# Layer 0's output reassociated, and the front of a two-layer graph kernel in another order

**Profile.** The page is one execution under the profiler, slowest core; times in us unless marked ns, Lnnn a source line. Parts: engine busy times, 40 slices in busy tenths (PEclk is TensorE's granted clock), DMA queues, the critical chain, the costliest instruction groups (busy, mean ns, idle before and its releaser), DMA issues.

```text
span 243.1 us, 4717 instructions; the slowest of 8 cores (237.3 to 243.1 us)
## 1 busy us (share of the span) xinstructions
PE 226.0 (93%) x1774; PEld 167.0 (69%) x1774; DVE 184.2 (76%) x322; ACT 159.9 (66%) x277; POOL 74.0 (30%) x91
## 2 busy tenths in 40 slices
PE   3797999998799999889999999999999999999992
PEld 1596888986499898566666666666666666657771
DVE  0627996379944766999789879788898878986864
ACT  2634777055590133999888988889889887886710
POOL 9000495067350660006031031050130310362262
PEclk9999999999889999999999999999999999999999
DMA  6999970000014414872011010010110110001012
GB/s 130 238 255 312 290 149 13 3 0 0 0 46 97 105 28 106 185 180 56 7 38 29 0 51 16 14 50 8 27 38 4 40 28 0 3 0 46 0 46 86
DMA packets 14501, 16.55 MB, mean 68 GB/s; under 512 B 2960, under 2 KB 11152, under 8 KB 14480
## 3 DMA queue, kind: packets, MB, share of 16 engines
q1 hardware_dynamic: 14480, 16.26, 25.9%
HBM read 8.39 MB, written 1.05 MB: 39 GB/s over the span
## 4 chain that ended last, share of the span: by engine, by line
PE 73%; DVE 7%; POOL 5%; DMA 4%; ACT 3%; SPq 3%; issue 2%; POOLq 0%; DVEq 0%
PE PS L704 25%; PE PS L544 15%; PE PS L718 13%; PE PS L692 12%; DMA bkc<-in_L_gnn_bk 4%; POOL QO L440 4%; PE PS L642 4%; PE PS L738 2%; DVE rel L1012 2%; ACT nr L909 1%; DVE rf L1020 1%; SPq L367 1%; SPq L365 1%; PE PS L603 1%; DVE w L999 1%
## 5 line engine op out<-in xcount | busy, mean ns | idle before, releaser
L1111 DVE CUSTOM_DVE_ANT_0 nr<-PS,negmask 128x1024 f32<-128x1024 f32 x64 | 77.9, 1218 | 6.6 <-PE PS L692 5.0
L909 ACT ACTIVATE nr<-nr,least 128x1024 f32<-128x1024 f32 x64 | 73.4, 1147 | 2.8 <-DVE least L1111 2.6
L704 PEld LDWEIGHTS PS<-ident,nr 128*128 128x128 f32 x512 | 54.8, 141 | 28.0 <-issue 24.3
L704 PE MATMUL PS<-ident,nr 128*128 128x128 f32 x512 | 70.1, 279 | 1.8 <-ACT pt L939 1.1
L939 ACT ACTIVATE pt<-PS 128x512 f32<-128x512 f32 x64 | 38.0, 594 | 16.5 <-PE PS L704 15.8
L1196 DVE COPY pt<-PS 128x512 f32<-128x512 f32 x56 | 38.6, 690 | 8.9 <-PE PS L704 8.3
L692 PE MATMUL PS<-KS,QS 128*128 128x512 f32 x128 | 45.1, 433 | 0.0
L478 POOL TENSOR_TENSOR rrow<-rowsum,minus 128x8 f32<-128x8 f32 (+1 forms) x8 | 12.5, 1562 | 89.6 <-ACT nr L909 89.6
L718 PE MATMUL PS<-pt,vs 128*32 128x256 f32 x448 | 35.2, 390 | 0.0
L544 PE MATMUL PS<-v0h,rel 128*128 128x256 f32 x128 | 24.2, 286 | 0.0
L867 ACT ACTIVATE rel<-rf 128x512 fp32r<-128x512 f32 x16 | 10.1, 630 | 20.8 <-DVE rf L1020 20.8
(11 more groups left out here) (101 smaller groups left out, 262.1 us busy)
## 6 DMA issues: line engine op xcount, KB each, us to landing
negmask<-in_adj SPq DMA_DIRECT2D x4, 1024.0 KB, 15.3
KS<-k SPq DMA_DIRECT2D x16, 128.0 KB
KS<-k SPq DMA_DIRECT2D x24, 64.0 KB, 2.0
QS<-QO SPq DMA_DIRECT2D x48, 32.0 KB, 1.8
xTin<-in_xT SPq DMA_DIRECT2D x4, 256.0 KB, 6.0
xs<-in_x SPq DMA_DIRECT2D x1, 1024.0 KB, 20.5
QS<-qlo SPq DMA_DIRECT2D x24, 32.0 KB, 1.9
out<-x SPq DMA_DIRECT2D x3, 256.0 KB, 2.2
```

The costliest lines, as they stand in the source:

```text
L704: last = nc.tensor.transpose(PS[:, 4 + k, i * P:(i + 1) * P], nr[:, u % NRING, t * P:(t + 1) * P], ident[:])
L909: act.activation(nr[:, u % NRING], nr[:, u % NRING], ACT.Exp, bias=least[:, u:u + 1], scale=-1.0, accum_out=rowsum[:, u:u + 1]).then_inc(p ...
L1111: v.tensor_tensor_reduce(out=nr[:, u % NRING], in0=PS[:, k:k + 2].rearrange("p k n -> p (k n)"), in1=negmask[:, q0 // P + qi], scale=1.0, ...
```

**Timings so far.**

| What | us |
|---|---|
| median of 2 runs (244.02 to 245.32) | 244.67 |
| the profiled execution's own time | 245.24 |
| span of its slowest core, core 6 | 243.1 |
| spans of its eight cores | 237.3 to 243.1 |
| TensorE busy | 226.0 (93%) |
| VectorE busy | 184.2 (76%) |
| ScalarE busy | 159.9 (66%) |
| GpSimd busy | 74.0 (30%) |

**Reference program.**

```python
def layer0(x, adjacency, Wq, Wk, Wv):
    q = einsum('bnd,ed->bne', x, Wq)
    k = einsum('bnd,ed->bne', x, Wk)
    v = einsum('bnd,ed->bne', x, Wv)
    rel = adjacency.T[None, :, :] * einsum('bnd,bmd->bnm', q, k)
    rel = rel / norm(rel, axis=2, keepdims=True)
    return einsum('bnm,bmd->bnd', rel, v)

def layer1(x, adj, ...):
    q, k, v = (x @ W + b, in 8 heads of 32)
    scores = q k^T / sqrt(32) + (1 - adj) * -1e9
    return (softmax(scores) v) @ Wo + bo

x = layernorm(x + layer0(x, adj, ...))
x = layernorm(x + layer1(x, adj, ...))
```

**Patch.**

- Layer 0's output is made as (rel^T x) Wv^T. The product z = x^T rel (256 by 512 for a half) is summed over the eight rel tiles in two PSUM banks that are no part of the ring; z is then split and multiplied with Wv^T into the four output tiles. v0 is no longer made; x is split instead.
- A rel tile is used by its z step as soon as it is split, so the rel tiles live in a ring of four instead of eight places.
- TensorE's order is a list: z of one tile alternates with rel of a later tile, the first half's last z steps, norms and outputs lie between the second half's rel tiles, and the second half's outputs lie between the projections. The key and query projections of the first half are all before the first score. VectorE and ScalarE follow the same order.
- Wq and Wk are loaded whole, x^T in two loads instead of four, x in two halves, the first half of adj in four parts.

```diff
-TURN_AT = 6
 PARTS = 3
 NRING = 3
-ADJ = 2
-PAIRS = T // 2
+ADJ = (4, 2)
+XPARTS = 4
 SQ = 4
 RF = 4
+RELS = 4
+LEAD = 3
 ADDS = T - 1
 POOL_TILES = {0: 2, 2: 4}
 OUR_TILES = {2: 2, 3: 3, 4: 4}
+def front_order():
+    order = [("G", 0, m) for m in range(C)]
+    order += [("rel", 0, m) for m in range(LEAD)]
+    for m in range(T - LEAD):
+        order += [("z", 0, m), ("rel", 0, m + LEAD)]
+    order += [("G", 1, m) for m in range(C)]
+    order += [("z", 0, T - 3), ("rel", 1, 0), ("z", 0, T - 2), ("rel", 1, 1), ("z", 0, T - 1)]
+    order += [("rel", 1, 2), ("nsq", 0), ("rel", 1, 3)]
+    order += [("out", 0, t) for t in range(TH)]
+    order += [("z", 1, 0), ("rel", 1, 4), ("z", 1, 1), ("rel", 1, 5), ("z", 1, 2), ("rel", 1, 6), ("z", 1, 3)]
+    order += [("rel", 1, 7), ("z", 1, 4)]
+    order += [("x1T", 0, c) for c in range(C)]
+    order += [("z", 1, m) for m in range(5, T)]
+    order += [("qk", 0, 0), ("nsq", 1)]
+    order += [("out", 1, t) for t in range(TH)]
+    order += [("qk", 0, 1), ("qk", 0, 2), ("v1", 0, 0), ("v1", 0, 1)]
+    order += [("x1T", 1, c) for c in range(C)]
+    order += [("qk", 0, 3)]
+    order += [("qk", 1, 0), ("qk", 1, 1), ("v1", 1, 0), ("v1", 1, 1)]
+    order += [("qk", 1, 2)]
+    return order
+FRONT = front_order()
+LATE = {("qk", 1, 3): COLS}
...
-    jobs = [("v0", p) for p in range(T // 4)]
-    jobs += [("G", 0, m) for m in range(C)]
-    jobs += [("v0", p) for p in range(T // 4, T // 2)]
-    jobs += [("rel", 0, m) for m in range(T)]
-    jobs += [("G", 1, m) for m in range(C)]
-    jobs += [("out", 0, t) for t in range(TH)]
-    jobs += [("rel", 1, m) for m in range(TURN_AT)]
-    jobs += [("x1T", 0, c) for c in range(C)]
-    jobs += [("rel", 1, m) for m in range(TURN_AT, T)]
-    jobs += [("qk", 0, 0), ("qk", 0, 1)]
-    jobs += [("out", 1, t) for t in range(TH)]
-    jobs += [("qk", 0, 2), ("v1", 0, 0)]
-    jobs += [("x1T", 1, c) for c in range(C)]
-    jobs += [("v1", 0, 1)]
-    jobs += [("qk", 1, 0), ("qk", 1, 1), ("v1", 1, 0), ("v1", 1, 1)]
-    jobs += [("qk", 1, 2), ("qk", 0, 3), ("qk", 1, 3)]
-    return jobs
+    return [name for name in FRONT if name[0] != "z"] + list(LATE)
...
-        vs, v0h = overlay(T * D, [("vs", [P, T, D], F32)], [("v0h", [P, T, D], F32R)])
+        vs, xh = overlay(T * D, [("vs", [P, T, D], F32)], [("xh", [P, T, D], F32R)])
...
-        pt, nr, rel, xT, v0l, k1, G, _, x1Tb = overlay(
+        pt, nr, rel, xl, w0, _, xT, w1in, _, k1, G, _, x1Tb, _, z = overlay(
             2 * HPG * T * GQ + NRING * N,
             [("pt", [P, 2, HPG, T, GQ], F32), ("nr", [P, NRING, N], F32)],
-            [("rel", [P, 2, T, HALF], F32R),
+            [("rel", [P, 2, RELS, HALF], F32R),
+             ("xl", [P, T, D], F32R),
+             ("w0", [P, 3, C, D], F32), ("after_w0", [P, C * D], F32),
              ("xT", [P, 2, C, N], F32R),
-             ("v0l", [P, T, D], F32R),
+             ("w1in", [P, 3, C, D], F32), ("after_w1in", [P, C * D], F32),
              ("k1", [P, 2, N], F32),
              ("G", [P, 2, C, HALF], F32R)],
-            [("before_x1Tb", [P, 2 * T * HALF], F32), ("x1Tb", [P, 2, C, HALF], F32R)])
+            [("before_x1Tb", [P, HPG * T * GQ], F32), ("x1Tb", [P, 2, C, HALF], F32R)],
+            [("before_z", [P, 2 * RELS * HALF + T * D], F32), ("z", [P, 2, C, HALF], F32R)])
...
-            for c in range(C):
-                for w, src in enumerate((wq0, wk0)):
-                    sp.dma_start(w0[:, w, c], wview(src)[:, c]).then_inc(w0_in[c], 16)
+            for w, src in enumerate((wq0, wk0)):
+                sp.dma_start(w0[:, w], src.rearrange("(p c) e -> p c e", c=C)).then_inc(w0_in, 16)
+            for h in range(2):
+                cols = slice(h * HALF, (h + 1) * HALF)
+                sp.dma_start(xTin[:, :, cols], xTv[:, :, cols]).then_inc(xT_in[h], 16)
+            def load_adj(h, k):
+                cols = slice(h * HALF, (h + 1) * HALF)
+                tiles = slice(k * T // ADJ[h], (k + 1) * T // ADJ[h])
+                sp.dma_start(negmask[:, tiles, cols], adjv[:, tiles, cols]).then_inc(adj_in[h][k], 16)
+            def load_x(h):
+                tiles = slice(h * TH, (h + 1) * TH)
+                sp.dma_start(xs[:, tiles], xv[:, tiles]).then_inc(x_in[h], 16)
+            load_adj(0, 0)
+            load_x(0)
+            for k in range(1, ADJ[0]):
+                load_adj(0, k)
+            load_x(1)
             sp.dma_start(w0[:, 2], wview(wv0)).then_inc(wv0_in, 16)
-            for p in range(PAIRS):
-                cols = slice(2 * p * P, 2 * (p + 1) * P)
-                sp.dma_start(xTin[:, :, cols], xTv[:, :, cols]).then_inc(xT_in[p], 16)
+            for k in range(ADJ[1]):
+                load_adj(1, k)
             for w, src in enumerate((wq1, wk1, wv1)):
                 sp.dma_start(w1in[:, w], wview(src)).then_inc(w1_in, 16)
             for dst, src in ((bqc, bq1), (bkc, bk1)):
                     sp.dma_start(dst[:, c:c + 1], src[c * P:(c + 1) * P].rearrange("(p a) -> p a", a=1)) \
                       .then_inc(w1_in, 16)
-            for h in range(2):
-                cols = slice(h * HALF, (h + 1) * HALF)
-                for k in range(ADJ):
-                    tiles = slice(k * T // ADJ, (k + 1) * T // ADJ)
-                    sp.dma_start(negmask[:, tiles, cols], adjv[:, tiles, cols]).then_inc(adj_in[h][k], 16)
-                if h == 0:
-                    sp.dma_start(xs[:], xv).then_inc(x_in, 16)
             sp.dma_start(wo[:], wview(wo1)).then_inc(wo_in, 16)
             for dst, src in ((bvb, bv1), (bob, bo1)):
...
             pe.wait_ge(consts, 6)
-            for c in range(C):
-                pe.wait_ge(w0_in[c], 16 * 2)
-                for m in range(C):
+            pe.wait_ge(w0_in, 16 * 2)
+            for m in range(C):
+                for c in range(C):
                     last = mm(PS[:, SUMS + m, 0:D], w0[:, 0, c, m * P:(m + 1) * P], w0[:, 1, c, :],
                               start=(c == 0), stop=(c == C - 1))
             last.then_inc(setup_pe, 1)
-            def project_g(h):
+            def project_g(h, m):
                 cols = slice(h * HALF, (h + 1) * HALF)
-                to = [start_job(("G", h, m)) for m in range(C)]
-                for k in range(2):
+                to = start_job(("G", h, m))
+                if h == 0 and m == 0:
+                    pe.wait_ge(xT_high, C)
+                    pe.wait_ge(setup_high, 1)
+                for k, r in ((0, 0), (0, 1), (1, 0)):
+                    if h == 0 and m == 0 and r:
+                        pe.wait_ge(setup_low, 1)
+                    if m == 0 and k:
+                        pe.wait_ge(xT_low, C * (h + 1))
                     for c in range(C):
-                        for m in range(C):
-                            for r in range(2 - k):
-                                last = mm(to[m], A0[:, r, c, m * P:(m + 1) * P], xT[:, k, c, cols],
-                                          start=(k == c == r == 0), stop=(k == 1 and c == C - 1))
-                            if k == 1 and c == C - 1:
-                                last.then_inc(bank_filled, 1)
-            def values0(h):
-                for p in range(h * PAIRS // 2, (h + 1) * PAIRS // 2):
-                    pe.wait_ge(xT_low, C * (p + 1))
-                    to = start_job(("v0", p))
-                    for i in range(2):
-                        for c in range(C):
-                            t = 2 * p + i
-                            last = three_passes(to[:, i * D:(i + 1) * D],
-                                                lambda r: xT[:, r, c, t * P:(t + 1) * P],
-                                                lambda k: wv0T[:, k, c, :], c == 0, c == C - 1)
-                    last.then_inc(bank_filled, 1)
-            pe.wait_ge(wv0_low, 1)
-            values0(0)
-            pe.wait_ge(setup_low, 1)
-            project_g(0)
-            values0(1)
-            def rel_tiles(h, tiles):
-                if tiles[0] == 0:
-                    wait_drained(("G", h, C - 1))
-                for m in tiles:
-                    to = start_job(("rel", h, m))
+                        last = mm(to, A0[:, r, c, m * P:(m + 1) * P], xT[:, k, c, cols],
+                                  start=(k == c == r == 0), stop=(k == 1 and c == C - 1))
+                last.then_inc(bank_filled, 1)
+            def rel_tile(h, m):
+                to = start_job(("rel", h, m))
+                if h == 0 and m == TH:
+                    pe.wait_ge(xT_low, C * 2)
+                for r, k in ((0, 0), (1, 0), (0, 1)):
                     for c in range(C):
-                        last = three_passes(to, lambda r: xT[:, r, c, m * P:(m + 1) * P],
-                                            lambda k: G[:, k, c, :], c == 0, c == C - 1)
-                    last.then_inc(bank_filled, 1)
+                        if m == 0 and r == k == 0:
+                            pe.wait_ge(high, cut_high(("G", h, c)))
```

(364 more changed lines are left out.)

99 lines of the change are left out of this document (21 added, 78 removed).

**After the run.** Slower: a run takes 0.99% more time than it did.

The changed kernel takes 246.42 us (median; 245.45 to 249.07) against 243.96 us for the kernel before in the same session: a ratio of 1.0099, 95% interval 1.0063 to 1.0136. It is 1% slower; 239.7 us was forecast. The ratios, and the medians from here on, leave out single executions of 260 us and above, in which the cores of one die show a lower clock; with its one counted in, the median before is 243.99 us.

The account below looks back on a forecast made before the run. TensorE was taken to pace the front, then DMA issue: first rel at 13.5 us, last z near 67, second half's keys near 85, first score 4 us later; 4.5 to 5 us gained, 239.7 us, range 236.5 to 243.2.

Parts of the forecast that it names:

- The size of the prize: TensorE before the first score: 4.45 of 6.00 us worked between 62 and 68 us; gain must come from idle time.
- The matmul work: TensorE's front: v0 (5.9 us) and old outputs (23.7) dropped, z (22.4) and new outputs (5.9) added, some 1.3 us less.
- The start: Wq and Wk arrive near 5.2 us; 4.1 us setup, split of A, 2.8 us G; first rel at 13.5 us.
- The copies: Behind the last z: 24 key and query loads at 0.64 us each, second half's keys near 85 us, not 89.47.
- The attention behind it is the same: Behind the first score, which follows the keys by 4 us: attention unchanged, so about 4.5 to 5 us are gained.
- The other side: Rel ring or mask splits stall TensorE 1 us at some ten z tiles, loads late: about 250 us; chance 0.04.

**Why the prediction was wrong.**

The main cause of the outcome: the change took away some of TensorE's waits in the middle of the front, where little was to be had, and set up others at both ends that cost more. With 8 of the 24 key and query copies left out the ratio to the kernel before fell from 1.0099 to 1.0021; with layer 1's weights loaded and split in a better order it fell to 1.0042; with both and the second half normalised ahead of a split, to 0.9947. The copies left out are work that the result needs, but in the kernel before they held nothing up: SyncE's queue stood idle there for 2.5 to 4.6 us ahead of the second half's keys. Which share of the 1.5% belongs to the waits themselves and which to TensorE's clock falling behind them was not separated.

Two steps of the prediction failed above all. Its sum put the first rel tile at 13.5 us; on a slow core it came at 17.07 us, and these 3.6 us, with 0.9 us for slower copies, make up the 4.5 us by which the first score came later than forecast (93.50 instead of 89 us). And it took all that follows the first score to be unchanged, where five of the eight cores lost another 1.3 to 1.7 us.

- **The size of the prize.** The prediction set its gain against TensorE's idle time on one core, the slowest of the profile: 4.45 us of work in 6.00 between 62 and 68 us, at a clock of 0.75, and a first score at 93.38 us. The idle time was the program's, but there was little of it: from the first outputs to the first score TensorE waited 3.5 us on that core and 3.4 us on another. The rest of that core's loss was its own. Ahead of its first rel it waited 1.24 us for the split of G, which six of the eight cores did not, and behind its waits its clock alone fell, which cost some 1.8 us (57.98 us from the first outputs to the first score, against 56.23). The median core had its first score at 90.57 us, and the profiled execution of before was itself above the median, 245.24 against about 244.0 us.
- **The matmul work.** Forecast: the same columns, 1.3 us less, at the rates of the old rows. The timelines agree: from the first rel to the last z 53.5 us were forecast, waits of 1 us included, and on a late core there were 53.7 (17.07 to 70.73 us).
- **The start.** The first rel was forecast at 13.5 us. It came at 12.6 to 17.1 us. Wq and Wk let the setup end at 8.4 us, but ScalarE splits x^T ahead of A, and the 512 KB load of its first half landed as late as 10.0 us, so that G started at 11.8 us on that core. Then the twelve matmuls of G took 3.2 to 5.5 us where 2.8 were forecast, also on cores with hardly a wait ahead of them (5.33 us behind 0.78 us on core 3); on core 0 the granted clock was 0.50 from 11 to 17 us. On the cores that did start early the gain was lost again: the first z step waited up to 2.1 us for x, and the second half's first rel tile started at 40.12 us on the core whose first rel came at 12.59, and at 40.38 us on the one with 17.07, behind the weights' split. Taking the weights out of its way moved the first outputs from 48.9 to 50.7 us to 46.8 to 48.8. The prediction had no term for when x^T and x land, and its 2.8 us for G took the full clock.
- **The copies.** The prediction saw that SyncE's queue would decide, and the chain was right: it put the drain of the first key projection 3 us after the last z, and the first copy went out after 3.08; then 24 copies one after the other, and the score 4 us behind (3.4). The copies took 16.3 us instead of 15.4, 0.68 each. With the late start they ended at 90.07 instead of 85 us, and the second half's keys started later than before on every core. The Trainium skill's page "DMA: Bandwidth & Descriptors", under "Anatomy of one DMA", puts a fixed cost of about 2.0 us on a transfer, for GpSimd's path; the copies here, on SyncE's, land after 1.9 to 2.0 us as well, but what adds up is the 0.68 us from one issue to the next. Moving the second half's transpose forward without touching the copies gained nothing (ratio 1.0097), and the first score then waited 2.06 us for them.
- **"The attention behind it is the same."** Behind the first transpose it is, 145.5 to 145.9 us on every core of both kernels. From the first score to that transpose it was not: 4.2 us before, 5.5 to 5.9 us after on five of the eight cores. TensorE waited 0.4 to 0.6 us and then 1.2 us for keys, and the granted clock fell to 0.50 to 0.52, the lower of the two levels; six matmuls of 512 columns took 2.67 us where the same six took 1.56 before. The Trainium skill's page "TensorE: Matmul & The Clock Gate", Part 1, says that a gate halves TensorE's clock by how busy it has lately been; these rows agree.
- **The other side.** The prediction's way to a slower kernel was a wait of 1 us at each of some ten z tiles, with late loads. The z tiles ran back to back on the late cores, 1.36 us each in turn with rel; the loads were the half of it that came true.

One idea of the study itself was not borne out either: that the projection which used to stand between the first two scores was missed there. Put back, it left a wait of 0.83 us behind the second half's transpose, on three cores the clock fell there, and the kernel took 246.43 us in four runs.

**What to carry to other kernels.**

When work that hides a chain of small copies is taken away or moved, price the chain from the moment at which it can start: here 24 issues of 0.68 us followed the last z step, where before most of them ran under 12 us of outputs. Read waits and clock on several cores before counting idle time as a prize, since one core can have lost time to a fallen clock that the others kept. And a wait of about 1 us can cost more than itself: in these traces it is followed on some cores by 3 to 4 us at half clock, so that a wait moved to another place can cost there what it cost before.

**What the runs showed of the hardware.**

- The fall of the clock moves with the wait. In the changed kernel it stands at 96 to 98 us behind waits for keys; with the projection back behind the first score, between 84 and 92 us behind waits of 1.37 and 0.83 us; with the weights first, at 72 to 78 us behind the 1.05 us wait for GpSimd's sums. Only some of the eight cores show it (five, three and four). In the last two cases all cores have the waits; in the changed kernel the three cores without the fall waited ahead of the second score alone, by the same 1.2 us.
- The start differs by core by up to 4 us: the first G of the kernel before started between 12.07 and 16.14 us, behind longer waits for loads and, on some cores, matmuls at a slower rate (24 of 256 columns took 5.46 us on core 4 and 3.04 on core 5). On six cores that difference came through to the first score within 0.3 us.
